# A four-layer decoder on eight cores: every filler matmul of TensorE is taken out

## The edit

All 13 calls of `keep_clock` and the function itself go; every wait and every product of the computation stays, in the same order on each engine. 424 matmul records (212 products) leave TensorE's queue. Three calls stood around the transposes that open a sublayer (4 ahead of the wait for x, 5 or 10 behind it, 2 behind the transposes), the others in gaps of single sublayers.

```diff
-            def keep_clock(n, bank):
-
-                for _ in range(n):
-                    pe.matmul(bank[:, 0:P], ONES[:], ONES[:], start=True, stop=True)
-
             def transposed(p, ready=xn_ready):
 
                 if p != "L0a":
-                    unused = {"L3a": PS[2], "L3x": PS[6]}.get(p, PS[4])
-                    keep_clock(4, unused)
                     x_free(p)
-                    keep_clock(10 if p in BIT else 5, unused)
                 for i in range(B):
                     pe.wait_ge(ready.sem, ready.at(p, i))
                     mm = pe.transpose(PS[7][:, tok(i)], XN[:, i, :], ident)
                 mm.then_inc(xnt_psum.sem, 1)
-                if p != "L0a":
-                    keep_clock(2, unused)
...
                 queries(p)
-                keep_clock(2, PS[4])
...
-                keep_clock(8, PS[7])
                 for i in range(B):
                     pe.wait_ge(hq_ready.sem, hq_ready.at(p, i))
...
             product1(0)
-            keep_clock(8, PS[7])
             transposes1(1)
-            keep_clock(5, PS[7])
             product1(1)
...
             project1(1).then_inc(y_psum.sem, 1)
-            keep_clock(10, PS[1])
             cross("L1x")
...
-            keep_clock(9, PS[0])
             pe.wait_ge(lnbeta_ready, 1)
...
-            keep_clock(6, PS[0])
             pe.wait_ge(proj_ready.sem, proj_ready.at(p))
...
-            keep_clock(10, PS[3])
             pe.wait_ge(o_squares, 1)
...
-            keep_clock(5, PS[3])
             pe.wait_ge(gated, 1)
...
-            keep_clock(6, PS[6])
             pe.wait_ge(p3_ready, 1)
```

## The computation

```python
def _L0_ffn_ref(x, w_gate, w_up, w_down):          # L1_ffn is of the same kind, with gelu
    ...
    gate = jax.nn.silu(_bitlinear(x, w_gate))      # activations rounded to 8 bits, weights to -1, 0, 1
    up = _bitlinear(x, w_up)
    return _bitlinear(gate * up, w_down)

def _L1_attn_ref(x, Wq, bq, Wk, bk, Wv, bv, Wo, bo, gamma, beta):   # 16 heads of 64
    q = jnp.einsum('bsd,dhk->bshk', x, Wq) + bq
    ...
    attn = jax.nn.softmax(scores, axis=-1)
    ctx = jnp.einsum('bhqs,bshk->bqhk', attn, v)
    attn_out = jnp.einsum('bqhk,hkd->bqd', ctx, Wo) + bo
    y = x + attn_out
    ...
def _L1_xattn_ref(query, key, value, mask, Wq, bq, Wk, bk, Wv, bv, Wo, bo):   # 16 heads of 8
    ...
    scores = jnp.where(mask, jnp.float32(-1000000000.0), scores)
    attn = jax.nn.softmax(scores, axis=-1)
    out = jnp.einsum('bhqk,bhkd->bqhd', attn, v)
    return out.reshape(out.shape[0], -1, EMBED) @ Wo.T + bo
```

## Where the time went without the edit

| | before |
|---|---|
| time, median of 3 (range) | 334.77 us (332.03 to 335.77) |
| the profiled execution's own time | 335.92 us |
| its span (slowest core, 3) | 333.9 us |
| spans of the 8 cores | 324.8 to 333.9 us |
| mean granted TensorE clock, core 3 | 0.913 |
| PE busy | 243.1 us (73%), 1809 matmuls |
| DVE, ACT, POOL busy | 210.8, 137.8, 86.9 us |
| fillers, PE busy | 61.8 us, 424 matmul records |
| chain that ended last | PE 37%, DVE 27%, issue 13%, ACT 11% |

### One profiled run, no edit

How to read it: one execution, slowest core, us unless ns; L and a number is a source line. 1 busy time by engine, 2 the same in 40 slices (tenths; PEclk the granted TensorE clock), 3 DMA queues, 4 the chain that set the end, 5 groups by cost and what they waited for, 6 DMA issues and landing times.

```text
span 333.9 us, 4896 instructions; the slowest of 8 cores (324.8 to 333.9 us)
## 1 busy us (share of the span) xinstructions
PE 243.1 (73%) x1809; PEld 185.5 (56%) x1809; DVE 210.8 (63%) x545; ACT 137.8 (41%) x287; POOL 86.9 (26%) x102
## 2 busy tenths in 40 slices
PE   0789989976996988988488888887789250055773
PEld 0666764665865985557475546776555250045662
DVE  1469449645389536955564595474799669995432
ACT  2545554474344400536644155434647152231221
POOL 3000087000814200001000730002754506840000
PEclk9999999996997999999799999899979685575999
DMA  7999300000000000000000002000000000000000
GB/s 150 326 304 279 131 1 0 2 2 0 0 0 2 2 1 0 2 2 0 0 2 2 1 2 63 2 0 1 0 2 0 0 0 1 0 0 2 1 0 16
DMA packets 3575, 10.84 MB, mean 32 GB/s; under 512 B 736, under 2 KB 1760, under 8 KB 3168
## 3 DMA queue, kind: packets, MB, share of 16 engines
q1 hardware_dynamic: 3120, 10.16, 10.3%
q10 hardware_dynamic: 432, 0.38, 0.4%
HBM read 10.40 MB, written 0.13 MB: 32 GB/s over the span
## 4 chain that ended last, share of the span: by engine, by line
PE 37%; DVE 27%; issue 13%; ACT 11%; POOL 4%; DMA 3%; DVEq 3%; SPq 1%; POOLq 0%; ACTq 0%
PE PSA L667 6%; PE PSA L588 6%; DMA W<-in_w 3%; DVE W L1877 3%; PE PSA L712 3%; DVE W L1896 3%; PE PSA L864 2%; PE PSA L723 2%; DVE PH L1488 2%; DVE MX L1486 2%; PE PSA L1083 2%; POOL RSTD L452 2%; ACT KM L1162 2%; DVE HIST L1906 2%; PE PSA L909 2%
## 5 line engine op out<-in xcount | busy, mean ns | idle before, releaser
L588 PE MATMUL PSA<-ONES 128*128 128x128 f32 x424 | 61.8, 303 | 20.3 <-POOL W L562 20.1
L588 PEld LDWEIGHTS PSA<-ONES 128*128 128x128 f32 x424 | 59.3, 219 | 21.8 <-POOL W L562 20.5
L452 POOL TENSOR_TENSOR RSTD<-VEPS,HALF 128x2 f32<-128x2 f32 x14 | 9.8, 701 | 172.0 <-DVE VEPS L1440 172.0
L667 PE MATMUL PSA<-KM,QN 128*128 128x512 f32 x64 | 30.9, 607 | 3.3 <-DVE PH L1488 1.0
L1172 ACT ACTIVATE PH<-PH 128x1024 f32<-128x1024 f32 x16 | 17.0, 1060 | 21.5 <-DVE PH L1479 15.3
L1155 ACT ACTIVATE XNT<-PSA 128x256 f32<-128x256 f32 x10 | 3.8, 383 | 46.2 <-PE PSA L599 46.2
L667 PEld LDWEIGHTS PSA<-KM,QN 128*128 128x128 f32 x64 | 11.2, 189 | 17.0 <-issue 9.1
L1151 ACT ACT_TABLE_LOAD x15 | 19.2, 1283 | 2.5 <-issue 2.2
L1486 DVE TENSOR_REDUCE MX<-PSA 128x8 f32<-128x1024 f32 x16 | 19.4, 1214 | 1.1 <-PE PSA L676 0.8
L1488 DVE TENSOR_TENSOR PH<-PSA,MX 128x1024 f32<-128x1024 f32 x16 | 19.6, 1225 | 0.5
L712 PE MATMUL PSA<-K,PH 128*128 128x128 f32 x128 | 16.4, 276 | 1.0 <-ACT PH L1172 1.0
(11 more groups left out here) (336 smaller groups left out, 537.7 us busy)
## 6 DMA issues: line engine op xcount, KB each, us to landing
W<-in_w SPq DMA_DIRECT2D x1, 2048.0 KB, 19.0
W<-in_w SPq DMA_DIRECT2D x1, 1412.0 KB, 26.1
ROWS<-in_rows SPq DMA_DIRECT2D x1, 1232.0 KB, 13.9
W<-in_w SPq DMA_DIRECT2D x2, 512.0 KB, 23.7
W<-in_w SPq DMA_DIRECT2D x1, 768.0 KB, 11.7
W<-in_w SPq DMA_DIRECT2D x3, 256.0 KB, 22.0
W<-in_w SPq DMA_DIRECT2D x1, 640.0 KB, 7.8
KM<-in_sel SPq DMA_DIRECT2D x1, 512.0 KB, 3.8
```

The lines of the kernel that those rows point to most:

```text
L452: pool.tensor_tensor(dst, src, HALF[:], ALU.pow).then_inc(root_ready.sem, 1)
L588: pe.matmul(bank[:, 0:P], ONES[:], ONES[:], start=True, stop=True)
L667: return pe.matmul(banks[n], QN[:, n, tok(i)], KM[:, i, 4 * h:4 * h + 4].rearrange("p r t -> p (r t)"), start=p != "L1x", stop=p != "L0a", ...
```

## A guess before measuring

At sublayer entries TensorE's first transposes wait for VectorE and GpSimd to update and normalize x. 334.8 - 8 (fillers off the chain) + 19 (lower clock) = 346 us, put at 345 for matmuls hidden behind VectorE; range 335 to 356 us.

## Measured

Change in run time: +4.7%.

The kernel without fillers takes 349.88 us (median of 4 runs, 349.75 to 350.3) against 334.37 us (4 runs, 332.03 to 335.77): the ratio is 1.0472, with a 95% interval of 1.0438 to 1.0507.

A forecast was written before the change was run, and what follows sets the result against it.

The forecast's parts named there:

- The main cause is TensorE's clock: At sublayer entries without fillers: idle stretches of some 4 to 6 us drop the grant to 0.50, slowing the first products.
- An entry costs about 1.75 us, and 2 to 3.5 us where the work is sparse: Per entry: some 3.5 us of work at half clock costs about 1.75 us; 2 to 3.5 us where TensorE's work is sparse.
- Two thirds of the fillers that overrun the entries come back, 8 us: At sublayer entries: the four longest filler pieces on the chain last 11.8 us; two thirds return, 8 us with smaller pieces.
- The loss of 19 us: Clock cost summed over some ten entries that are warm now or warmed by the fillers: about 19 us.
- less 1 us for matmuls hidden behind VectorE: Some slowed matmuls hide behind VectorE, so the sum of 346 us was put at 345 us.
- The strongest way to the other side: Clock falls only where real work is sparse and off the chain: 3 us lost, 8 gained, 330 us; faster 0.12.

## Review

### Why the prediction was right in sign and size, and where its terms were not

The prediction was 345 us, in a range of 335 to 356, with 0.70 for slower; measured was 349.88 us, 4.7% slower.

**The main cause is TensorE's clock, as predicted.** With the fillers gone, TensorE is idle while VectorE and GpSimd update and normalize x. The granted clock falls from 1.00 (2.4 GHz) to 0.50 (1.2 GHz), and the products of the computation behind the idle stretch run at about half speed (the last group of products took 3.78 us in place of 2.05). The mean granted clock of the slowest core went from 0.913 to 0.771, and the same 1385 matmul records cover 214.8 us in place of 187.8. Measured from one normalization of x to the next, the sublayers outside L3a grew by 20.0 us together (medians over the cores; 18.6 us from slowest core to slowest core). It is local and it can be undone: with the fillers put back at the entries of the last two sublayers alone, these two gave back 4.6 of 6.3 us, and those from L0f to L2f kept their lengths within 0.05 us.

**An entry costs about 1.75 us, and 2 to 3.5 us where the work is sparse (L0f, L1f, L2f, L3x, L3f): right on the mean, not on the parts.** The ten sublayers grew by 0.2 to 3.8 us, 2.0 us on the mean. Where TensorE's work is sparse the clock did stay low longer: it fell in the idle stretch at L1f's entry and came back only 23 us later, in L2a. But a low clock is not by itself time lost: in L1f, where TensorE had work in 4.8 of the 16 us from 158 to 174 us, it cost 0.2 us. L0f grew by 1.4 and L2f by 1.5 us, below the estimate too, L3x by 2.5 and L3f by 3.8 us, as its two large groups of products went from 1.99 and 2.05 to 3.78 us each. Putting the loss at the entries alone was too narrow as well. With only the 131 fillers around the transposes that open a sublayer taken out, the sublayers outside L3a grew by 12.8 us; with only the 81 in gaps inside the sublayers taken out, by 7.1 us.

**Two thirds of the fillers that overrun the entries come back, 8 us: wrong, and the step that failed.** The four pieces of 11.8 us on the chain of the slowest core gave back 2.5 us there: from the start of the normalization's short product on GpSimd (RSTD, the reciprocal root) to the first projections 0.25 us at L0x, 1.24 us at L1a and 0.23 us at L2f (each the distance before less the one after), and 0.73 us between the products of L1a. A fifth piece, of 2.34 us in a gap of L3a, gave back 0.03 us. In the place of such a filler stands the wait for the normalized x, the softmax or the gate, which comes nearly as late. The filler was the last link of the chain ahead of the product, and it hid a wait almost as long. At L1a the 1.24 us were paid for at once: the projections behind went from 7.17 to 9.81 us. And there was something to gain there only because the filler itself ran at 0.50: on the five cores where it ran at 1.00 (2.1 us in place of 3.5 on the slowest) the projections began 2.19 us after that product, ahead of the 2.35 us without fillers.

**The loss of 19 us was near.** On the slowest core the sublayers outside L3a grew by 18.6 us net of those 2.5 us, so by this account the slower clock cost about 21 us there. The sum had 19 us, less 1 us for matmuls hidden behind VectorE. Both terms were off towards a faster kernel, by 5.5 and 3 us, and more than half of that was made up by a term that the sum didn't have, the next one. So the forecast of 345 us was as near as it was in part by luck.

**Not foreseen, and put at nothing in the sum: five microseconds that the change gives back in L3a.** Before, on four of eight cores a 4.5 us product of GpSimd started just ahead of a pair of two-operand products of VectorE or between the two, and the pair took 4.97 to 5.1 us in place of 0.76. In the profile of the kernel after, no core has the overlap: the slow cores' 81.4 to 82.0 us became 76.8. GpSimd's product waits there for copies of TensorE's products, and began 32.8 us after the sublayer's normalization in place of 30.4 to 30.8 on those four, VectorE's pair 31.4 us in place of 30.6. That TensorE's clock decides the order fits 38 of the 40 profiled cores of the five kernels in which that product of GpSimd has no further wait (the other two had TensorE at 0.81 for much of the time): where TensorE's stretch at 0.50 that begins 14 to 19 us after the normalization lasted 6.8 us, GpSimd came behind the pair (24 cores, all eight of the kernel after), and where it lasted 3.4 us the two overlapped (14 cores). It was not tried by itself. Nor is the order fixed by the change: with fillers put back behind L3a only, one core of eight had the short stretch and the overlap. With one wait of GpSimd that removes the overlap the kernel with fillers took 328.48 and 331.37 us, and the one without fillers 349.94 us. The fillers are worth about 20 us; the comparison shows 15.5 because the kernel before carries the overlap.

**The strongest way to the other side, 330 us with a loss of clock of 3 us and a gain of 8 us:** it fell on both terms, about 21 us lost and 2.5 us gained.

### What to carry to other kernels

A filler on the chain of waits isn't time to be had: ask when what stands behind it in the queue would have been ready, and what speed it would run at. A matmul's time has to be read with the granted clock of its stretch, and where TensorE's products are few, one idle stretch can leave the clock low through the whole of the stages behind it. What that costs has to be read stage by stage: it was 0.2 us in L1f and 3.8 us in L3f. Compare stages on all cores before crediting a change: here two lengths of one stage, made by the order of two other engines, which differed by core,, hid a quarter of the effect and made a partial change look as costly as the whole.

### What the runs showed of the hardware that was not expected

- Two products of VectorE with two inputs each in SBUF, 0.76 us as a pair, took 4.97 to 5.1 us when GpSimd's 4.5 us product with two inputs had started up to 0.13 us ahead of the pair or up to 0.22 us behind its start, ahead of the second. One of the two took 4.6 to 4.75 us and ended 0.3 us behind GpSimd's product. A reduction of VectorE with one input that was running when the same product began kept its 0.69 us. The Trainium skill, "SBUF — State Buffer", section "Who interferes with whom", has a VectorE instruction with two SBUF inputs contend with a GpSimd instruction that reads SBUF, and never a reduction on this chip. The trace agrees on both.
- The low clock outlasts thin work: after the change TensorE was at 0.50 from 158 to 181 us, though TensorE had three microseconds of work between 169 and 173 us.
- With the entries' fillers out and GpSimd's product kept behind the pair, L3a still took 77.6 to 79.2 us on six cores, against 76.8 us in the kernel without any filler and with the same wait. The four cores with 79.2 us had a stretch at 0.50 from 35 to 39 us after L3a's rstd that the two with 77.6 us had not, but took 12.5 us in L3x where those took 13.7. Why both are above 76.8 us was not tried.
